# Quantizing the late weights in two parts per engine, two steps later in the first slot

### What is the reference?

```python
def fp4_quant_dequant(x):
    xb = x.reshape(shape[:-1] + (shape[-1] // BLOCK, BLOCK))
    scale = jnp.maximum(jnp.max(jnp.abs(xb), axis=-1, keepdims=True) / 6.0, 1e-12)
    xn = xb / scale
    idx = jnp.searchsorted(_MID, jnp.abs(xn))
    return (_GRID[idx] * jnp.sign(xn) * scale).reshape(shape)

def fp4_linear(x, w):
    return jnp.einsum('bsk,nk->bsn', fp4_quant_dequant(x), fp4_quant_dequant(w))

# per batch item and head: scores of all 64 queries against 1601 keys,
# their mean, maximum and variance -> temperature t -> softmax(qk / (2 t)) V
```

### What was edited?

VectorE did operations 0 to 5 of a call at one step, and GpSimd operations 6 and 7 at the next step and 8 and 9 at the one after. Now VectorE does operations 0 to 3 at the call's step and 4 and 5 at the next, and GpSimd does 6 and 7 two steps after the call's step, and 8 and 9 three steps after. The four calls of slot 0 stand at steps 8, 14, 20 and 26 in place of 6, 12, 18 and 24; the two calls of slot 1 keep steps 10 and 16. The parts run after the maxima and sums of their step on VectorE, and after the subtraction of their step on GpSimd. The operations and their sizes are the same.

```diff
--- before.py
+++ after.py
@@ -98,7 +98,7 @@
 NCST = 4
 
 
-QN, QN_HEAD = 10, 6
+QN = 10
 WQ_CALLS = 6
 WT_USES = 9
 TL_USES = 15
@@ -110,7 +110,8 @@
 SETUP_MV = SETUP_LN = SETUP_HALVES + 2 * TILES
 SETUP_ALL = SETUP_LN + TILES + DB + 3 + 3
 
-WQ_SLOT = {0: {6: 0, 12: 1, 18: 2, 24: 3}, 1: {10: 4, 16: 5}}
+WQ_SLOT = {0: {8: 0, 14: 1, 20: 2, 26: 3}, 1: {10: 4, 16: 5}}
+WQ_VE, WQ_POOL = [range(0, 4), range(4, 6)], [range(6, 8), range(8, 10)]
 W_SLOT = {1: {12: 0, 14: 1, 16: 2, 18: 3, 21: 4, 24: 5}, 2: {12: 6, 14: 7, 16: 8}}
 
 T_AT = {"wo": 20, "h_t": 26, "state": 30, "u": 32, "g": 34, "y": 42, "out": 46, "x_t": 53, "gate0": 55, "up0": 57,
@@ -1279,9 +1280,8 @@
                         nc.gpsimd.tensor_tensor(c[:, 1, :, 0:n], stage[:, w, :, 0:n],
                                                 c[:, 0, :, 0:n].bitcast(F32), ALU.subtract).then_inc(ctx_lo, 1)
                     for first, call in WQ_SLOT.get(s.b, {}).items():
-                        if 0 < step - first <= (QN - QN_HEAD) // 2:
-                            op = QN_HEAD + 2 * (step - first - 1)
-                            quantize(pool, nc.gpsimd, *weight_rows(call), range(op, op + 2))
+                        if 0 <= step - first - len(WQ_VE) < len(WQ_POOL):
+                            quantize(pool, nc.gpsimd, *weight_rows(call), WQ_POOL[step - first - len(WQ_VE)])
                     if s.has(2, B + 1) and step == FIN_AT[1]:
                         divide(s)
                     if s.last:
@@ -1385,12 +1385,12 @@
             assert c.n == SETUP_ALL
             dve.wait_ge(setup, c.n)
 
-            def weights(call):
-                if call == 0:
+            def weights(call, part):
+                if part == 0 and call == 0:
                     dve.wait_ge(late_in, 16 * NLATE)
-                else:
+                elif part == 0:
                     dve.wait_ge(qc, QN * call)
-                quantize(dve, nc.vector, *weight_rows(call), range(QN_HEAD))
+                quantize(dve, nc.vector, *weight_rows(call), WQ_VE[part])
 
             def maxima(s, u):
                 ch, p = unit1(u)
@@ -1625,8 +1625,9 @@
                             key_column(s_, what)
                     if s.has(2, B + 1) and step in FIN_AT:
                         finish(s, FIN_AT.index(step))
-                    if s.b in WQ_SLOT and step in WQ_SLOT[s.b]:
-                        weights(WQ_SLOT[s.b][step])
+                    for first, call in WQ_SLOT.get(s.b, {}).items():
+                        if 0 <= step - first < len(WQ_VE):
+                            weights(call, step - first)
                     if s.last:
                         tail(s.last, step + 2 * STEPS, s)
                     if s.tail_at(step):
```

### Where does the old version spend its time?

The page is one execution under the profiler, slowest core; times in us unless marked ns, Lnnn a source line. Parts: engine busy times, 40 slices in busy tenths (PEclk is TensorE's granted clock), DMA queues, the critical chain, the costliest instruction groups (busy, mean ns, idle before and its releaser), DMA issues.

```text
span 1203.9 us, 39710 instructions
## 1 busy us (share of the span) xinstructions
PE 1121.5 (93%) x15215; PEld 914.4 (76%) x15215; DVE 812.9 (68%) x2128; ACT 763.1 (63%) x1547; POOL 405.0 (34%) x420
## 2 busy tenths in 40 slices
PE   3868799999999999999999999999999999999965
PEld 2545588888888787878887887878888888877743
DVE  4466667677776776677767777586767777766255
ACT  2434477776756676677766776767776777665521
POOL 2267352223232331443143333243234324310223
PEclk9957799898979998999989998999899999988777
DMA  4611010201010111101020101101010200000000
GB/s 133 195 29 27 14 37 12 62 11 43 18 40 25 37 30 28 37 4 53 11 54 12 46 20 37 29 17 48 24 33 12 55 11 20 4 5 3 7 1 9
DMA packets 46817, 38.93 MB, mean 32 GB/s; under 512 B 14576, under 2 KB 46000, under 8 KB 46640
## 3 DMA queue, kind: packets, MB, share of 16 engines
q1 hardware_dynamic: 46640, 36.41, 11.0%
HBM read 34.30 MB, written 2.10 MB: 30 GB/s over the span
## 4 chain that ended last, share of the span: by engine, by line
PE 82%; DVE 9%; issue 3%; ACT 2%; DMA 2%; POOL 1%; SPq 1%; DVEq 0%; ACTq 0%; POOLq 0%
PE s1p L716 15%; PE s2p L747 13%; PE pjp L662 13%; PE pjp L669 13%; PE pvp L764 10%; PE s2p L679 3%; PE tlp L860 2%; PE tlp L854 1%; DVE est L1407 1%; PE tlp L799 1%; PE tlp L878 1%; PE s2p L737 1%; DVE negm L1401 1%; PE s2p L649 1%; PE tlp L821 1%
## 5 line engine op out<-in xcount | busy, mean ns | idle before, releaser
L1401 DVE TENSOR_REDUCE negm<-s1p 128x1 f32<-128x400 f32 (+1 forms) x512 | 289.9, 566 | 181.6 <-PE s1p L716 179.2
L1060 ACT ACTIVATE ering<-s1p,negm 128x400 f32<-128x400 f32 (+1 forms) x512 | 303.8, 597 | 117.4 <-DVE negm L1401 112.2
L1071 ACT ACTIVATE pring<-s2p 128x512 f32<-128x512 f32 x427 | 241.4, 567 | 145.9 <-PE s2p L747 142.6
L1407 DVE BATCH_NORM_STATS2 est<-ering 128x6 f32<-128x400 f32 (+1 forms) x512 | 290.7, 568 | 19.9 <-ACT ering L1060 19.9
L716 PE MATMUL s1p<-kt,qbd 32*128 32x400 f32 (+1 forms) x1024 | 292.3, 585 | 10.6 <-ACT ering L1060 8.2
L747 PE MATMUL s2p<-q2bd,kt 32*128 32x128 f32 (+1 forms) x3192 | 237.9, 279 | 0.0
L747 PEld LDWEIGHTS s2p<-q2bd,kt 32*128 32x128 f32 (+1 forms) x3192 | 226.9, 191 | 6.3
L662 PE MATMUL pjp<-cr,wkv 128*128 128x256 f32 (+1 forms) x1344 | 197.4, 300 | 27.5 <-DVE vt L1373 19.4
L662 PEld LDWEIGHTS pjp<-cr,wkv 128*128 128x128 f32 x1344 | 176.3, 203 | 44.0 <-issue 27.7
L1279 POOL TENSOR_TENSOR cr<-stage,cr 128x512 fp32r<-128x512 f32 (+1 forms) x112 | 130.4, 1165 | 217.8 <-ACT cr L1051 217.8
L669 PE MATMUL pjp<-wkv,cr 128*128 128x256 f32 (+1 forms) x1200 | 181.0, 301 | 7.8 <-ACT kt L1033 7.8
(11 more groups left out here) (280 smaller groups left out, 1110.7 us busy)
## 6 DMA issues: line engine op xcount, KB each, us to landing
stage<-in_ctx SPq DMA_DIRECT2D x96, 256.0 KB, 2.9
qbd<-q_dram SPq DMA_DIRECT2D x128, 8.0 KB, 1.6
stage<-in_ctx SPq DMA_DIRECT2D x16, 65.0 KB, 2.6
vt<-in_x SPq DMA_DIRECT2D x1, 1024.0 KB, 6.7
q_dram<-late SPq DMA_DIRECT2D x1, 1024.0 KB, 4.7
late<-in_x SPq DMA_DIRECT2D x7, 128.0 KB, 2.2
out_y<-late SPq DMA_DIRECT2D x7, 128.0 KB, 1.7
late<-in_gate SPq DMA_DIRECT2D x1, 768.0 KB, 5.0
```

The costliest lines, as they stand in the source:

```text
L1060: nc.scalar.activation(ering[:, u % 3, 0:w], s1p[u % 3][:, 0:w], ACT.Exp, bias=negm[s.par][:, p, c:c + 1]).then_inc(s1_exp, 1)
L1071: nc.scalar.activation(ring_place(s, v)[0:m, 0:n], s2_bank(s, v)[0:m, 0:n], ACT.Exp).then_inc(s2_exp, 1)
L1401: nc.vector.tensor_reduce(negm[s.par][:, p, ch:ch + 1], s1p[u % 3][:, 0:w], AX.X, ALU.max, negate=True).then_inc(s1_max, 1)
L1407: nc.vector.bn_stats(est[:, p, ch, :], ering[:, u % 3, 0:CH[ch][1]]).then_inc(s1_sum, 1)
```

### How long did it take before?

| | before |
|---|---|
| median of 3 runs | 1201.48 us (1199.61 to 1203.65) |
| profiled execution, its span | 1205.8 us, 1203.9 us |
| TensorE busy | 1121.5 us, 93% |
| VectorE busy | 812.9 us, 68% |
| ScalarE busy | 763.1 us, 63% |
| GpSimd busy | 405.0 us, 34% |
| chain that ended last | TensorE 82%, VectorE 9%, issue 3% |

### What was expected?

TensorE was taken to bound the kernel from 187 us, but not the first slot, about 46 to 119 us. Terms 7 + 4 + 1 - 1.5 = 10.5 us; 1201.5 - 10.5 = 1191 us, 1183 to 1199 in 8 of 10.

### What happened to the run time?

Run time went down by 0.68%.

The changed kernel took 1193.91 us (median of 20 runs, 1187.72 to 1201.49) against 1202.97 us before (20 runs, 1195.3 to 1209.16). The ratio, taken of the means, is 0.9932, with a 95% interval of 0.991 to 0.9953: some 8 us, or 0.7%, faster; the medians lie 9.1 us apart. The profiled execution took 1193.51 us, its span is 1191.6 us.

The account below looks back on a forecast made before the run.

Parts of the forecast that it names:

- The gap: First slot, 58 to 70 us: of 7.8 us that TensorE idled, 7 us won by moving the subtraction ahead.
- The clock's term: First slot, after the long gap: higher granted clock for part of what follows, 4 us won, as VectorE also limits pace.
- The wait between calls: First slot: each call waits for the one before; six steps no faster than about 12.5 us; 1.5 us given back.
- one for one: From 187 us on TensorE has hardly a gap, so time saved earlier should move the kernel's end equally.
- 1 us for maxima between the two parts: The split lets maxima in between a call's VectorE parts, also in the following slot: 1 us won.
- strongest way to the other side: Last call's GpSimd part delays following slot's step 1 subtraction; TensorE idles, clock halved longer: about 1206 us; slower 0.05.

### Why was the prediction right, and which of its terms were not?

**The direction, the place and the range were right.** Forecast were 1191 us, from 1183 to 1199, by a gain of 10.5 us; measured were 1193.91 against 1202.97 us, a ratio of 0.9932, some 8 us. The main cause is the one forecast, a shorter first slot: in it GpSimd no longer does its 8.1 us of the first quantization ahead of the small subtraction that the next key projection needs, and the calls stand late enough for that. With this slot alone as changed, and the slot after it as before, the kernel took 1193.39 us against 1204.12 (ratio 0.9914), as much as the whole change. With the order alone put back in the changed kernel, TensorE's gap came back as a wait of 11.25 us, the first slot ended at 123.67 us and not at 112.45, and the kernel took 1198.73 us against 1203.47: 0.45% was left of the whole change's 0.7% (1.05% in a second measurement), with intervals that overlap. And that wait is twice the 5.72 us of the kernel before. So the order is shown as the cause of the slot's length, and only the slot as a whole as a cause of the kernel's time. The first slot ends 7.1 us earlier in the first pair of profiles (119.56 to 112.45) and 6.5 in the second (120.52 to 114.02; each of the two kernels was profiled twice), but 1.75 and 3.1 us of that are there ahead of any changed instruction. Counted from VectorE's maxima of step 6, the last ones ahead of any change, the slot takes 62.06 to 63.99 us in three profiles with the old slot and 58.63 to 58.67 in three with the new one, so the change itself is worth 3.4 to 5.4 us there.

**The gap was worth a little less than taken.** The forecast took 7 of the 7.8 us that TensorE idled from 58 to 70 us as won. It idles 2.06 us there now (12 - 9.94), so 5.8 us went. Of the 7.8 us, 5.72 were the wait for the subtraction (4.96 in the second profile of the kernel before), and 2.08 a wait for exponentials while VectorE held the maxima back. The subtraction's own input was ready at 62.55 us, and it ran at 68.49; timeline of ScalarE in the kernel before:

```profile
62.25 0.30 ACT L1051 ACTIVATE cr<-stage 128x132 fp32r<-128x132 f32 x1
```

**The clock's term was wrong.** The forecast gave 4 us for a higher clock once the long gap is gone. From 58 us to the end of the slot, TensorE was busy 46.82 us at a granted clock of 0.64 before and 41.95 us at 0.72 after, which would bear it out; in the second pair of profiles it was 46.14 us at 0.70 before and 47.32 us at 0.66 after. In the second profile of the changed kernel, 90 to 100 us reads 0.50 with TensorE busy all 10.00 us; in the first it reads 0.95 with TensorE busy 4.99. Yet counted from step 6 the slot takes 58.67 and 58.63 us: whatever the clock, the calls on VectorE and GpSimd, one after another, set its pace, so a higher clock won nothing in this slot.

**The wait between calls cost more than 1.5 us.** The forecast let a call's 3.4 us on VectorE and 8.1 us on GpSimd set the pace of six steps at 12.5 us. The changed calls start at 56.71, 69.25, 83.39 and 97.16 us, that is 12.5, 14.1 and 13.8 us apart, 2.9 us more in all than the forecast's pace; in the second profile the four take the same 40.45 us. In the kernel before no call had to wait for another; now VectorE waits 4.3 us in two places in the first profile and 2.1 us in three places in the second. In the timeline of TensorE in the first profile the last of these waits shows as a gap of its own, with the projection behind it at half speed again (clock 0.50 over its 2.93 us); in the second profile this gap is 2.15 us:

```profile
101.24 2.93 PE L663 MATMUL pjp<-cr,wkv 128*128 128x256 f32 x12 [5.88 <-ACT vt L1021]
```

The wait between calls shows with the order alone too. With GpSimd's parts of the first call moved behind the subtraction, and the calls left where they were, TensorE's idle time from 58 to 70 us was 2.1 us, but the next call then made it wait 4.57 us at 76 us, and the kernel took 1200.66 us against 1203.47 (ratio 0.9984, with 1 in its interval). That this wait is the reason is not shown: counted from step 6, its first slot took 59.65 us, only 1.0 us more than the changed one.

**Time saved did not move the end one for one.** The forecast took it so, since TensorE has hardly a gap from 187 us on. In the profile with the order alone the second slot ended at 184.88 us, within 2 us of the changed kernel's two profiles (182.89 and 183.99), and yet that execution took 1205.25 us, against 1193.51 and 1194.85 for theirs and 1205.8 and 1203.8 for the kernel before. With GpSimd's parts one step later and nothing else changed, the second slot ended at 184.24 us, and the ratio to the kernel before is only 0.9972 (1202.77 us against 1206.5). So the forecast's sum came near the measured 8 us in part by luck: the clock's 4 us were not won in the first slot, and the stages behind both slots, where no code differs, made up for a part of them.

**The second slot went the other way in sum.** The forecast gave 1 us for maxima between the two parts there. By itself the split of that slot is worth much more: with it alone the slot took 66.02 us against 68.78, and the kernel 1194.68 us against 1206.5 (ratio 0.9899). So this split alone gives as much as the first slot alone, by a way that the forecast all but left out. But on top of the changed first slot it adds nothing, and the slot is 70.44 and 69.97 us long in two profiles, longer than before (68.78 and 68.86). Busy time of TensorE and granted clock from the first slot's end to the second's, for the changed kernel and then for the second slot's split alone (window, its length, busy us of PE, PEld, DVE, ACT, POOL, PEclk, DMA share, GB/s):

```profile
112.45:182.89 70.44, 65.60 (x729) 52.69 (x728) 45.42 (x110) 43.85 (x86) 29.33 (x23) 0.76 0.10 26
```

```profile
116.99:183.01 66.02, 58.68 (x732) 47.48 (x728) 45.44 (x110) 43.95 (x86) 29.29 (x22) 0.87 0.11 28
```

The instructions are the same, and TensorE idles less in the changed kernel (4.8 us against 7.3), but is busy 6.9 us longer. A granted clock of 0.76 over 70.44 us, with the two levels of 1.2 and 2.4 GHz, means 2 x 0.24 x 70.44 = 33.8 us at half speed; 0.87 over 66.02 us means 17.2 us. From 120 to 150 us the rows of the changed kernel's first profile read 0.50 throughout, with TensorE busy 10.00 of the last 10 us (in its second profile 0.52, 0.67 and 0.67):

```profile
120.00:130.00 10.00, 8.34 (x29) 5.36 (x29) 5.61 (x13) 6.90 (x13) 1.64 (x2) 0.50 0.00 0
130.00:140.00 10.00, 8.94 (x35) 6.32 (x35) 7.41 (x19) 3.21 (x7) 2.68 (x2) 0.50 0.08 18
140.00:150.00 10.00, 10.00 (x85) 7.75 (x84) 6.35 (x15) 5.61 (x12) 7.70 (x6) 0.50 0.27 72
150.00:160.00 10.00, 10.00 (x155) 9.05 (x148) 5.25 (x11) 6.65 (x13) 7.80 (x5) 0.82 0.02 6
```

All eleven profiles go the same way: the second slot took 65.26 to 66.02 us where its clock was 0.87 to 0.90, 68.78 to 68.86 at 0.85, and 69.08 to 70.53 at 0.76 to 0.81. The forecast's strongest way to the other side had two steps, and one of them shows here: the second slot's early subtraction was not held up (it ran at 112.44 us, its input was ready at 112.10), but half speed lasts longer. So what the first slot wins seems in part given back as half speed in the second: of 7.1 and 6.5 us, 5.4 are left at its end in both pairs of profiles, and counted from step 6 it is 3.7 and 2.3 us.

**What stays open.** That the two parts of the change, by slot or by kind, are worth 0.9 to 1.1% each and 0.7 to 1.05% together is measured; half speed in the second slot would account for it in the profiles, but no run held the clock, so it is not shown as the cause. Nor is the rest of the gain: at most 5.4 of some 8 us are there at the end of the second slot, and the others come later, where the program is that of before.

The granted clock of every run says where to look. Its mean was 0.923 in 17 runs of the kernel before and 0.928 in the 12 with the first slot alone; 2 x (1 - clock) x span makes 185 and 171 us at half speed. On another chip it was 0.922 in 17 runs of the kernel before and 0.937 in the six with the second slot's split alone, 189 and 149 us. With the order alone, which gained little, it is 181 against 184 us. So less half speed goes with each gain over all runs and not only in one profile, but not in one proportion: with GpSimd's parts one step later it is 176 against 189 us, and the gain only some 3 us. If TensorE set the pace in those stretches, 14 us less at half speed would be worth at most 7 of the first slot's 10.7 us; this is an estimate from these clocks. What makes the later slots run at the higher clock stays open.

### What carries over to other kernels?

Where two engines work through the same steps in order, look at what stands right behind a long batch of work without urgency: here a 0.4 us subtraction waited 5.9 us, from 62.55 to 68.49, behind 8.1 us of a weight preparation that nobody needed before the next slot. Move the batch behind the urgent operation, and move the whole train of such batches with it when they wait for one another: the order alone gave 0.16%, not clear of noise, the order with later calls 1.0%. Try the parts of such a change one at a time, since here either half gave all of it. And compare stages from a point that lies ahead of the edit: 1.75 to 3.1 us of what looked won in the first slot here was already there.

### What was not expected of the hardware?

The slots after the change are one program in all these kernels, and yet slots 2 to 4 took 191.60 us in one profile (the changed kernel with the order put back), 193.2 to 193.3 in three others and 198.9 to 199.0 in four, among them both of the kernel before; the remaining three lie between (194.9 to 198.0). From 187 to 252 us, with TensorE busy 63.93 to 63.97 of 65 us in either case, the granted clock was 0.92 in the longest ones and 0.97 in the kernel with the split at the old steps:

```profile
187.00:252.00 65.00, 63.97 (x989) 54.45 (x988) 46.54 (x119) 49.39 (x99) 16.12 (x16) 0.97 0.13 35
```

A few microseconds of lead can thus grow or melt in stages that the edit never touched. The clock also differs ahead of any changed instruction: from 44 to 52 us it was 0.79 and 0.72 in the two profiles of the kernel before, 1.00 and 0.58 in the two of the changed one, so it differs between two executions of one kernel. The Trainium skill, page "TensorE: Matmul & The Clock Gate", section "Part 1: The HAM clock gate", says that the window in which activity is judged is free-running and does not reset when a kernel starts; these four values agree with that, though they do not test it.

A small operation of VectorE can be held until a GpSimd operation beside it ends. The multiplication of 48 values (L478) takes 0.19 us, but 1.11 us at 71.00 in the changed kernel, until 72.11, while GpSimd's subtraction ran from 70.79 to 72.07. In the second profile of the changed kernel it takes 1.12 us, until 73.66, and the subtraction beside it ends at 73.62. Timeline of VectorE, then of GpSimd:

```profile
58.39 0.19 DVE L478 TENSOR_SCALAR qs<-qs 128x48 f32<-128x48 f32 x1
...
71.00 1.11 DVE L478 TENSOR_SCALAR qs<-qs 128x48 f32<-128x48 f32 x1
```

```profile
70.79 1.28 POOL L1280 TENSOR_TENSOR cr<-stage,cr 128x512 fp32r<-128x512 f32 x1
```
